# A fused FFN-attention-FFN kernel: the second block's operations reordered on TensorE, and its squares and high parts shared out anew

## What was changed

TensorE's order in block 1 is new: two hidden pairs first, then steps of the output projection between the others, and the fourth project_pair ahead of the fourth sum_rows. Pair 1 is squared (r to u) by VectorE instead of ScalarE. The high part of pair 3 is made by ScalarE from r. The square sq of pair 0 moves from VectorE to ScalarE. On VectorE the statistics (stats_out, moments, least_squares) stand behind the last low part instead of ahead of pair 3's parts.

```diff
--- before.py
+++ after.py
@@ -33,8 +33,9 @@
 NPAIR = HID // (2 * P)
 W2P = 2 * P
 QUAD = 32
-SQ_ON_DVE = (0, 1)
-SQ_ON_ACT = (2, 3)
+U_ON_DVE, UH_ON_ACT = 1, 3
+SQ_ON_DVE = (1,)
+SQ_ON_ACT = (0, 2, 3)
 NCHUNK = 2 * NPAIR
 LN_EPS = 1e-5
 RMS_EPS = float(np.finfo(np.float32).eps)
@@ -162,7 +163,7 @@
                                                          sem("tern_done"))
         LN_SEMS = "bn_done aggr_done eps_done rstd_done xn_done turned".split()
         ln_sem = [{n: sem(f"n{i}_{n}") for n in LN_SEMS} for i in range(3)]
-        FFN_SEMS = ("xh_done xl_done h_done relu_done u_done uh_act uh_dve ul_done y_done ssq_done sq_dve sq_act rows_done "
+        FFN_SEMS = ("xh_done xl_done h_done relu_done u_done uh_act uh_dve u_dve ul_done y_done ssq_done sq_dve sq_act rows_done "
                     "rows_out rows_turned ms_done gain_done x_done").split()
         ffn_sem = [{n: sem(f"f{i}_{n}") for n in FFN_SEMS} for i in range(2)]
         ATT_SEMS = ("wcp_done wc_done xt_done kp_done qp_done rp_done xcp_done xc_done ks_done qs_done rs_done va_done "
@@ -212,9 +213,17 @@
             g0, g1 = ROWS[group]
             return qk[:, g0:g1, :].unsqueeze(2).to_broadcast([P, g1 - g0, 4 if group == KEYS else 2, HD])
 
-        def high_on_act(ph):
-
-            return ph == 0
+        def high_on_act(ph, pair):
+
+            return ph == 0 or pair == UH_ON_ACT
+
+        def wait_hidden(e, ph, pair):
+
+            s = ffn_sem[ph]
+            if ph == 1 and pair == U_ON_DVE:
+                e.wait_ge(s["u_dve"], 1)
+            else:
+                e.wait_ge(s["u_done"], pair + 1 - int(ph == 1 and pair > U_ON_DVE))
 
 
         @block.tensor
@@ -556,23 +565,23 @@
             residual(1)
             for k in range(KD):
                 project_turned(1, k)
+            hidden_pair(1, 0)
+            hidden_pair(1, 1)
             project_out(0, 0)
-            hidden_pair(1, 0)
+            hidden_pair(1, 2)
+            project_out(0, 1)
+            hidden_pair(1, 3)
             project_out(1, 0)
-            hidden_pair(1, 1)
-            project_out(0, 1)
-            hidden_pair(1, 2)
+            project_pair(1, 0)
             project_out(1, 1)
-            hidden_pair(1, 3)
-            project_pair(1, 0)
             sum_rows(0)
             project_pair(1, 1)
+            project_pair(1, 2)
             sum_rows(1)
-            project_pair(1, 2)
             sum_rows(2)
+            project_pair(1, 3)
             sum_rows(3)
             turn_rows()
-            project_pair(1, 3)
 
 
         @block.scalar
@@ -591,9 +600,11 @@
                 s = ffn_sem[ph]
                 e.wait_ge(s["h_done"], pair + 1)
                 e.activation(r[:, pair, :], ps[:, H_BANK[pair], :], ACT.Relu).then_inc(s["relu_done"], 1)
+                if ph == 1 and pair == U_ON_DVE:
+                    return
                 e.wait_ge(s["relu_done"], pair + 1)
                 e.activation(u[:, pair, :], r[:, pair, :], ACT.Square).then_inc(s["u_done"], 1)
-                if high_on_act(ph):
+                if high_on_act(ph, pair):
                     e.activation(uh[:, pair, :], r[:, pair, :], ACT.Square).then_inc(s["uh_act"], 1)
 
             e.dma_start(x[:], hidden).then_inc(x_in, 16)
@@ -695,12 +706,19 @@
             heads_out(1)
 
             inputs_high(1)
-            for pair in range(NPAIR):
-                hidden_pair(1, pair)
             s = ffn_sem[1]
-            for pair in SQ_ON_ACT:
-                e.wait_ge(s["u_done"], pair + 1)
+
+            def hidden_square(pair):
+                wait_hidden(e, 1, pair)
                 e.activation(sq[:, pair, :], u[:, pair, :], ACT.Square).then_inc(s["sq_act"], 1)
+
+            hidden_pair(1, 0)
+            hidden_pair(1, 1)
+            hidden_square(0)
+            hidden_pair(1, 2)
+            hidden_pair(1, 3)
+            hidden_square(2)
+            hidden_square(3)
             e.wait_ge(s["rows_done"], 1)
             e.activation(row_sums[:], ps[:, ROWS_BANK, 0:P], ACT.Copy).then_inc(s["rows_out"], 1)
             e.wait_ge(a["wo_done"], NT)
@@ -765,19 +783,30 @@
 
             def hidden_high(ph, pair):
                 s = ffn_sem[ph]
-                e.wait_ge(s["u_done"], pair + 1)
+                wait_hidden(e, ph, pair)
                 e.tensor_copy(uh[:, pair, :], u[:, pair, :]).then_inc(s["uh_dve"], 1)
+
+            def hidden_units(pair):
+
+                s = ffn_sem[1]
+                e.wait_ge(s["relu_done"], pair + 1)
+                e.tensor_tensor(u[:, pair, :], r[:, pair, :], r[:, pair, :], ALU.mult).then_inc(s["u_dve"], 1)
 
             def hidden_low(ph, pair):
                 s = ffn_sem[ph]
-                e.wait_ge(s["u_done"], pair + 1)
-                e.wait_ge(s["uh_act" if high_on_act(ph) else "uh_dve"], pair + 1)
+                wait_hidden(e, ph, pair)
+                if ph == 0:
+                    e.wait_ge(s["uh_act"], pair + 1)
+                elif pair == UH_ON_ACT:
+                    e.wait_ge(s["uh_act"], 1)
+                else:
+                    e.wait_ge(s["uh_dve"], pair + 1)
                 e.tensor_tensor(ul[:, pair, :], u[:, pair, :], uh[:, pair, :].bitcast(F32),
                                 ALU.subtract).then_inc(s["ul_done"], 1)
 
             def hidden_square(pair):
                 s = ffn_sem[1]
-                e.wait_ge(s["u_done"], pair + 1)
+                wait_hidden(e, 1, pair)
                 e.tensor_tensor(sq[:, pair, :], u[:, pair, :], u[:, pair, :], ALU.mult).then_inc(s["sq_dve"], 1)
 
             def mean_square(ph):
@@ -925,16 +954,17 @@
                 e.bn_stats(bn[:, t, :], ps[:, X_BANK, D * t:D * t + D]).then_inc(ln_sem[2]["bn_done"], 1)
 
             inputs_low(1)
-            for pair in range(NPAIR):
-                if pair == NPAIR - 1:
-                    stats_out(0)
-                    stats_out(1)
-                    moments(2)
-                    least_squares(2)
+            for pair in (0, 1, 2):
+                if pair == U_ON_DVE:
+                    hidden_units(pair)
                 hidden_high(1, pair)
                 hidden_low(1, pair)
-                if pair in SQ_ON_DVE:
-                    hidden_square(pair)
+            hidden_square(1)
+            hidden_low(1, 3)
+            stats_out(0)
+            stats_out(1)
+            moments(2)
+            least_squares(2)
             mean_square(1)
             for t in range(NT):
                 update(1, t)
```

## What the kernel has to compute

```python
def _L0_ffn_ref(x, W_fc, W_proj):
    ...
    w1 = _ternary_weight(W_fc, GROUP)
    h = jnp.einsum('bsd,hd->bsh', x, w1)
    h = jnp.square(jax.nn.relu(h))
    hn = _rms_norm(h)
    w2 = _ternary_weight(W_proj, GROUP)
    return jnp.einsum('bsh,dh->bsd', hn, w2)
x = L0_attn_hidden_states
x = x + 0.5 * _L0_ffn_ref(_layernorm(x, axis=-1), L0_ffn_W_fc, L0_ffn_W_proj)
x = x + _L0_attn_ref(_layernorm(x, axis=-1), L0_attn_Wq, L0_attn_Wk, L0_attn_Wv, L0_attn_Wo)
x = x + 0.5 * _L0_ffn_ref(_layernorm(x, axis=-1), L0_ffn_W_fc, L0_ffn_W_proj)
return x
```

## The kernel as it stood

| | |
|---|---|
| time, median of 3 runs | 78.01 us (77.44 to 78.69) |
| the profiled execution's own time | 78.26 us |
| its span on the slowest core | 76.5 us (74.4 to 76.5 us over 8 cores) |
| TensorE matmul busy | 66.9 us (88%) |
| VectorE busy | 50.0 us (65%) |
| ScalarE busy | 45.3 us (59%) |
| GpSimd busy | 17.5 us (23%) |

### One profiled run, no edit

One profiled execution on the slowest core, in us unless ns is written; L12 is line 12 of the kernel. 1 busy time (PEld: TensorE's weight loads), 2 busy tenths in 40 slices (PEclk: granted clock), 3 DMA queues, 4 the chain that ended last, 5 costly groups with the idle time before them and its releaser, 6 DMA issues.

```text
span 76.5 us, 1308 instructions; the slowest of 8 cores (74.4 to 76.5 us)
## 1 busy us (share of the span) xinstructions
PE 66.9 (88%) x473; PEld 51.4 (67%) x473; DVE 50.0 (65%) x126; ACT 45.3 (59%) x94; POOL 17.5 (23%) x25
## 2 busy tenths in 40 slices
PE   2910999999999999999899999999999999999720
PEld 0200355898769975999579959687557689987610
DVE  4912999999999959295997756835022125998240
ACT  3203999999999204585948865757521529891400
POOL 5800046566626730307150000000000000000030
PEclk9999999999999999999999999999999999999999
DMA  0799998100000000000000000000000000000004
GB/s 1 226 164 277 234 349 281 54 0 0 4 9 0 0 0 0 0 0 4 0 0 0 9 0 0 0 0 0 0 9 0 0 0 0 0 0 9 0 0 137
DMA packets 2022, 3.38 MB, mean 44 GB/s; under 512 B 352, under 2 KB 608, under 8 KB 2016
## 3 DMA queue, kind: packets, MB, share of 16 engines
q1 hardware_dynamic: 1872, 3.03, 14.0%
q10 hardware_dynamic: 144, 0.26, 1.2%
HBM read 3.03 MB, written 0.26 MB: 43 GB/s over the span
## 4 chain that ended last, share of the span: by engine, by line
issue 50%; ACT 13%; DVE 13%; DMA 8%; PE 8%; POOL 3%; POOLq 1%; DVEq 1%
DMA wfc<-w_fc 8%; PE ps L370 4%; ACT prob L582 4%; ACT prob L583 4%; DVE prob L748 4%; DVE w_signed L756 3%; DVE ul L775 3%; PE ps L382 2%; POOL q_parts L992 2%; ACT k_st L646 1%; DVE x L806 1%; POOLq L76 1%; POOL gain L957 1%; DVE on_diag L795 1%; DVE prob L755 1%
## 5 line engine op out<-in xcount | busy, mean ns | idle before, releaser
L952 POOL TENSOR_TENSOR w<-prob,w_signed 128x512 fp32r<-128x512 bf16 x8 | 9.9, 1238 | 12.9 <-DVE w_signed L756 12.9
L657 ACT ACTIVATE prob<-ps 128x512 f32<-128x512 f32 x16 | 8.9, 596 | 4.0 <-PE ps L460 4.0
L893 DVE TENSOR_REDUCE nmax<-ps 128x2 fp32r<-128x512 f32 x16 | 10.1, 683 | 1.1 <-PE ps L433 1.0
L957 POOL TENSOR_TENSOR gain<-ms,neg_half 128x2 f32<-128x2 f32 x2 | 1.4, 706 | 34.4 <-DVE ms L790 33.2
L279 PE MATMUL ps<-w,uh 128*128 128x256 f32 x32 | 8.6, 305 | 0.0
L226 PE MATMUL ps<-filler 128*128 128x512 bf16 x17 | 7.1, 545 | 1.4 <-DVE filler L809 1.4
L267 PE MATMUL ps<-xh,w 128*128 128x256 f32 x32 | 7.9, 324 | 0.0
L279 PE MATMUL ps<-w,ul 128*128 128x256 f32 x32 | 7.7, 278 | 0.0
L775 DVE TENSOR_TENSOR ul<-u,uh 128x512 fp32r<-128x512 f32 x8 | 7.0, 887 | 0.4
L235 PE MATMUL ps<-prob,group_ones 128*128 128x512 bf16 x8 | 4.0, 506 | 3.6 <-ACT prob L582 3.6
L460 PE MATMUL ps<-ident_r,nmax 128*128 128x256 f32 x32 | 6.7, 292 | 0.1
(11 more groups left out here) (113 smaller groups left out, 138.6 us busy)
## 6 DMA issues: line engine op xcount, KB each, us to landing
wfc<-w_fc SPq DMA_DIRECT2D x4, 256.0 KB, 6.7
wproj<-w_proj SPq DMA_DIRECT2D x4, 256.0 KB, 8.7
wqkv<-w_qkv SPq DMA_DIRECT2D x1, 384.0 KB, 9.4
x<-hidden ACTq DMA_DIRECT2D x1, 256.0 KB, 6.5
wo<-w_o SPq DMA_DIRECT2D x1, 256.0 KB, 8.7
y<-x SPq DMA_DIRECT2D x2, 128.0 KB, 1.8
rope_sb<-rope SPq DMA_DIRECT2D x1, 16.0 KB, 8.8
```

The costliest lines, as they stand in the source:

```text
L657: e.activation(prob[:, :, w, :], halves(ps[:, ST_BANK[w % NST], :]), ACT.Exp, scale=HD ** -0.5).then_inc(a["exp_done"], 1)
L893: e.tensor_reduce(nmax[:, hp, t, :], halves(ps[:, MAX_BANK[m % NMAX], :]), AX.X, ALU.max, negate=True).then_inc(a["max_done"], 1)
L952: e.tensor_tensor(chunk_out(c), halves(w_mark[:, c, :]), halves(w_signed[:, c, :]), ALU.mult).then_inc(tern_done, 1)
```

## Expected

The prediction took TensorE to bound the second block, with a serial tail behind it. Its terms, 1.12 + 0.25 - 0.2, gave about 1.15 us more, so 79.1 us, 8 times in 10 between 78.4 and 79.8 us.

## Timing with the edit

Slower: a run takes 1.5% more time than it did.

The changed kernel takes 79.28 us (median of 6 runs, 78.67 to 79.71), against 78.03 us (6 runs, 77.44 to 78.71) before: ratio 1.0147, 95% interval 1.0095 to 1.0200. It is slower, by 1.25 us in the medians.

What follows compares the result with a forecast made beforehand.

Steps and rivals of the forecast that it cites:

- TensorE bounds the second block, and its gaps are not waits: Second block, 62.70 to 70.53 us: TensorE's operations follow one another with hardly a wait, so it sets the time.
- The forecast's way to the other side: Gaps between TensorE's operations are operand waits; earlier operands close some 1.2 us, leaving 77.9 us; no separate chance given.
- The projection pair costs 1.12 us once it is on the path: Last projection pair, moved from beside the tail to ahead of the last row sums, delays them by 1.12 us.
- The tail keeps its length: Serial tail from row sums to update stays as long as before, so the end moves as much as the row sums.
- VectorE's and ScalarE's parts of the change are not waited for: Second block: the last low part comes about 1.1 us earlier, but TensorE did not wait for what the change eases.
- The first step of the attention's output projection costs 0.25 us once it stands behind hidden pairs: Moved from ahead of hidden pair 0, where TensorE waited anyway, onto the path, this step adds 0.25 us.
- The changes of format, with the split row sums set against them, save about 0.2 us on balance: Grouped pairs save two format changes; isolated output step and split row sums bring as many back: at most 0.2 us won.
- the forecast sum of 1.15 us: Row sums and end of the second block come about 1.15 us later, from 1.12 + 0.25 - 0.2.

## Looking back

### Why the prediction was right

The kernel went from 78.03 to 79.28 us, ratio 1.0147 (interval 1.0095 to 1.0200), where 79.1 us and a range of 78.4 to 79.8 us had been forecast.

**The main cause** is that, in the second FFN (block 1), the fourth projection pair was put ahead of the fourth row sums on TensorE. A projection pair is eight matmuls of the second layer; the row sums add up the squares of the hidden units. Block 1 ends with a serial tail: row sums, their copy by ScalarE, their turning, the mean square, the gain, the update. Everything that stands ahead of the last row sums on a TensorE without waits delays that tail by its full length; what stands behind runs beside it. With this one call put back behind the turning, the changed kernel took 77.89 us, level with the kernel before, which took 77.68 us in that series (ratio 1.0035, interval 0.9991 to 1.0078), where the whole change had the ratio 1.0147. Block 1, from the first high input part to the update, then took 13.07 us instead of 14.34 us, where it had been 12.94 us.

- **TensorE bounds the second block, and its gaps are not waits: right.** With only the new shares of ScalarE and VectorE, and TensorE's old order, the last low part began 1.75 us earlier in the block, and the kernel took 77.66 against 77.68 us. The forecast's way to the other side, that hidden waits for operands would close some 1.2 us, falls with this.
- **The projection pair costs 1.12 us once it is on the path: right.** The trace after has 1.12 us for it too. With the split of the row sums that it causes, the price was 1.27 us.
- **The tail keeps its length: right.** 2.12 us from the copy of the row sums to the update before, 2.11 us after, and the update waited for the gain both times.
- **VectorE's and ScalarE's parts of the change are not waited for: right for the old order.** The last low part came 1.75 us earlier in the block, not about 1.1 us; as nothing waited for it, this had no effect. Under TensorE's new order the shares do matter a little: with that order alone block 1 took 14.48 us, 0.14 us more than with the whole change, as the pair then waits for its low part.
- **The first step of the attention's output projection costs 0.25 us once it stands behind hidden pairs: too small.** Putting it back ahead of the first hidden pair, where TensorE waits anyway, gave 0.46 us in block 1. The 0.25 us were read from the start of the step's row to the start of the next row. But the step is two fp32 matmuls which start 0.215 us apart, and the first matmul behind them is on record 0.03 us after the second of them, before that one is through. The step takes 0.43 us. That row spacing was the reading that failed.
- **The changes of format, with the split row sums set against them, save about 0.2 us on balance: right in size, wrong in its reason.** The forecast took this term from no row. The regroupings save 0.33 us and the split of the row sums costs 0.14 us, which leaves 0.19 us. But between output steps and hidden pairs the runs show no price for a change of format: an output step and a hidden pair take 1.37 us together, which is the 0.43 us of the two fp32 matmuls and the 0.94 us of the eight fp32r ones. What is saved comes from the projection pairs, two of which take 2.08 us in one run instead of 2.24 us, and from the row sums, of which 24 take 0.93 us in one run and 1.06 us as 8 and 16.

So the forecast sum of 1.15 us is 0.26 us short of the 1.41 us in the trace, and the mis-sized term is the output step: 0.43 to 0.46 us instead of 0.25 us. That 1.15 us came closer than this to the 1.25 us between the medians of whole runs is luck, as those leave anything from 0.7 to 1.6 us open.

By measured steps of block 1 the sum is: +1.27 us (last pair ahead of the last sums, the split included), +0.46 us (first output step out of a wait and onto the path), -0.33 us (the other regroupings): 1.40 us, from 12.94 to 14.34 us.

### What to carry to other kernels

Where a reduction is followed by a serial tail over several small engines, order the matmul queue so that the reduction's last part comes first and independent matmuls stand behind it, to run beside the tail; look at which operand the last instruction waits for before moving anything ahead of it. Here this was worth 1.27 us of 14.34 us. Work put into a gap in which TensorE waits anyway is free, and the same work elsewhere costs its length. Take that length from the spacing of its own matmuls and not from the start of the next row, since the first matmul behind it can be on record too early. An operand that comes earlier for an engine that does not wait for it is worth nothing.

### What the runs showed of the hardware that was not expected

- Fp32 matmuls of 256 columns start 0.215 us apart, fp32r ones 0.113 to 0.118 us, at a granted clock of 1.00. An output step of two fp32 matmuls between fp32r ones costs 0.43 us, and no more: the change of format costs nothing there, to within 0.01 us.
- A change to the row sums (fp32, 32 weight columns) does cost something. The last matmul of a projection pair and the row sums start 72.19 - 71.98 = 0.21 us apart, 0.1 us more than two matmuls of the pair; from an output step to the row sums it is 68.06 - 67.54 = 0.52 us, 0.09 us more than the step takes. Since this second case has fp32 on both sides, the format alone is not the reason. Its cause was not tried.
- The length of block 1 is the same on all eight cores to within 0.02 us before and 0.05 us after, while its start differs by 2.1 us before (58.32 to 60.43 us). A change of 0.3 us, which whole runs hardly show, is plain in such a stretch.
